# A recommendation tower: part of a lane sum moved from VectorE to a second accumulating DMA

**Profiler page.** How to read it: one execution, slowest core, us unless ns; L and a number is a source line. 1 busy time by engine, 2 the same in 40 slices (tenths; PEclk the granted TensorE clock), 3 DMA queues, 4 the chain that set the end, 5 groups by cost and what they waited for, 6 DMA issues and landing times.

```text
span 2333.2 us, 44072 instructions
## 1 busy us (share of the span) xinstructions
PE 2194.5 (94%) x9008; PEld 1654.7 (71%) x9008; DVE 2035.6 (87%) x5496; ACT 1801.6 (77%) x6415; POOL 1033.6 (44%) x929
## 2 busy tenths in 40 slices
PE   0689999999999999999999999999999999999999
PEld 0467777777777777777777777777777777777766
DVE  1389999999999999999999999999999999999992
ACT  0368888878888887888788888878887888888784
POOL 7524545354454545444454445445444444544110
PEclk9999999999999999999999999999999999999999
DMA  3467777777777777777777777777777777777650
GB/s 89 109 148 167 167 153 166 166 156 156 165 168 157 157 167 167 149 167 166 159 153 169 167 151 163 167 165 149 169 159 162 153 169 169 150 165 167 136 103 1
DMA packets 142322, 355.19 MB, mean 152 GB/s; under 512 B 30557, under 2 KB 41737, under 8 KB 141241
## 3 DMA queue, kind: packets, MB, share of 16 engines
q0 software_dynamic: 57664, 206.71, 47.8%
q1 hardware_dynamic: 84374, 146.58, 21.8%
q10 hardware_dynamic: 84, 0.14, 0.0%
HBM read 124.88 MB, written 8.66 MB: 57 GB/s over the span
## 4 chain that ended last, share of the span: by engine, by line
PE 78%; DVE 12%; issue 4%; POOL 2%; SPq 1%; DMA 1%; DVEq 1%; ACT 0%; ACTq 0%
PE parts L925 20%; PE parts L926 20%; PE parts L927 20%; PE x_sum L889 14%; DVE lanes L809 5%; POOL rows L401 2%; DVE p_sum L676 1%; DVE folded L706 1%; DVE relu_sum L714 1%; PE turned L873 1%; DVE pairs L643 1%; DMA other<-spread_from 1%; PE parts L956 1%; PE x_sum L882 1%; PE parts L958 1%
## 5 line engine op out<-in xcount | busy, mean ns | idle before, releaser
L925 PE MATMUL parts<-w_high,x_high 128*128 128x512 f32 (+1 forms) x2560 | 1156.9, 452 | 57.0 <-DVE lanes L809 53.1
L548 ACT ACTIVATE lanes<-parts,act_fields 128x128 f32<-128x128 f32 x3072 | 880.1, 399 | 279.3 <-PE parts L927 275.8
L809 DVE SCALAR_TENSOR_TENSOR lanes<-parts,dve_fields,lanes 128x128 f32<-128x128 f32 x3328 | 948.0, 341 | 132.5 <-PE parts L927 124.7
L926 PE MATMUL parts<-w_low,x_high 128*128 128x512 f32 (+1 forms) x2560 | 990.6, 387 | 0.0
L927 PE MATMUL parts<-w_high,x_low 128*128 128x512 f32 (+1 forms) x2560 | 990.4, 387 | 0.0
L548 ACT ACTIVATE scaled<-parts,act_fields 128x128 f32<-128x128 f32 x3072 | 848.6, 409 | 125.6 <-PE parts L927 123.4
L401 POOL DMA_INDIRECT rows<-tbl,idx x650 | 780.4, 1201 | 200.7 <-issue 199.4
L429 POOL DMA_DIRECT2D lanes<-scaled x256 | 248.0, 969 | 1007.9 <-ACT scaled L548 982.4
L925 PEld LDWEIGHTS parts<-w_high,x_high 128*128 128x128 f32 x2560 | 481.9, 188 | 266.1 <-DVE lanes L809 117.7
L926 PEld LDWEIGHTS parts<-w_low,x_high 128*128 128x128 f32 x2560 | 482.7, 189 | 170.7 <-issue 90.8
L927 PEld LDWEIGHTS parts<-w_high,x_low 128*128 128x128 f32 x2560 | 481.3, 188 | 96.7
(11 more groups left out here) (101 smaller groups left out, 670.3 us busy)
## 6 DMA issues: line engine op xcount, KB each, us to landing
lanes<-scaled POOLq DMA_DIRECT2D x256, 768.0 KB, 6.4
other<-spread_from SPq DMA_DIRECT2D x384, 234.0 KB
one<-spread_from SPq DMA_DIRECT2D x64, 234.0 KB
rows<-tbl,idx POOLq DMA_INDIRECT x650
spread_from<-fields_t SPq DMA_DIRECT2D x64, 132.0 KB
other<-spread_from SPq DMA_DIRECT2D x64, 88.0 KB
rest<-rest SPq DMA_DIRECT2D x63, 70.0 KB
rest<-rest_low SPq DMA_DIRECT2D x63, 70.0 KB
```

The lines of the kernel that those rows point to most:

```text
L548: last_one = nc.scalar.activation(into, parts[:, g % BANKS, S2 * j:S2 * (j + 1)], ACT.Copy, scale=act_fields[:, m, i:i + 1])
L809: nc.vector.scalar_tensor_tensor(out=into, in0=part, scalar=scale, in1=into if made else b2_rows[:], op0=ALU.mult, op1=ALU.add).then_inc(t ...
L925: nc.tensor.matmul(into, high, w2_high[:, w], start=True, stop=False)
L926: nc.tensor.matmul(into, high, w2_low[:, w], start=False, stop=False)
```

**Old kernel.**

- time, median of 3 runs (lowest to highest): 2334.82 us (2330.69 to 2337.01)
- profiled execution: its own time, its span: 2335.02 us, 2333.2 us
- busy: TensorE, VectorE, ScalarE, GpSimd: 94%, 87%, 77%, 44% of the span
- granted TensorE clock, mean: 0.994 of full speed
- steady part, 1000 to 1500 us: TensorE, VectorE, ScalarE, GpSimd busy: 488.53, 462.59, 407.61, 238.19 us
- the same: share of the DMA engines busy: 0.75
- products into `lanes` (VectorE), first and last start: 93.1 and 2262.4 us (ScalarE's first: 91.3)
- accumulating DMA of a slab: size, issue on GpSimd, issue to landing: 768 KB, 969 ns, 6.4 us (median; 5.7 to 10.4)

**Computes.**

```python
def _cin_layer(x0, xk, W, b):                      # 39 fields, 16 dims, 128 maps
    out = jnp.einsum('bhd,bmd,shm->bsd', xk, x0, W) + b[None, :, None]
    return jax.nn.relu(out)
x1 = _cin_layer(x0, x0, W1, b1)
x2 = _cin_layer(x0, x1, W2, b2)
p1 = x1.sum(axis=-1)
p2 = x2.sum(axis=-1)
z = jnp.concatenate([p1, p2], axis=-1)
h = jnp.concatenate([z, dense_ctx], axis=1)
h = jnp.maximum(h @ W_top1 + b_top1, 0.0)
h = jnp.maximum(h @ W_top2 + b_top2, 0.0)
y = h @ W_top3
```

**Patch.** A second accumulating DMA a slab, issued by GpSimd behind the next slab's large one, adds lanes 0 to 2 of the twelve summed lanes onto lanes 9 to 11. VectorE waits for it and then folds lanes 9 to 13 onto 4 to 8, and 6 to 8 onto 3 to 5; three lanes a dim are left, and two steps a quarter over all four dims fold those to one. The folds of a slab start three slabs behind its products; before it was two. The table of places is rewritten for eleven steps a quarter in place of fourteen.

```diff
--- before.py
+++ after.py
@@ -56,8 +56,9 @@
 HALF = NA // 2 * GROUP * S2
 D_LANES = 2
 LANES = HALF // S2 + D_LANES
-LEVELS = 3
-FOLDS = LEVELS * QDIMS + 2
+MORE = 3 * S2
+LEVELS = 2
+FOLDS = LEVELS * QDIMS + 3
 
 
 
@@ -83,8 +84,8 @@
 FIRST_X1_AT = (2, 2)
 X1_AT = (1, 4)
 SPLIT_AT = (2, 1)
-FOLD_AT = {(0, 3): [6], (0, 6): [7], (0, 9): [8], (1, 1): [9], (1, 3): [10], (1, 6): [11], (1, 9): [12],
-           (2, 1): [13], (2, 3): [0], (2, 6): [1], (2, 9): [2], (3, 3): [3], (3, 6): [4], (3, 9): [5]}
+FOLD_AT = {(0, 3): [2], (0, 6): [3], (1, 3): [4], (1, 6): [5], (2, 3): [6], (2, 6): [7, 8], (2, 9): [9],
+           (3, 1): [10], (3, 3): [0], (3, 6): [1]}
 P1_AT = (1, 9)
 P2_AT = (3, 9)
 AHEAD = 3
@@ -172,7 +173,7 @@
         x1_low = sb("x1_low", [P, 2, QCOLS], f32r)
         scaled = sb("scaled", [P, 2, HALF])
         lanes = sb("lanes", [P, QDIMS, LANES * S2])
-        folded = sb("folded", [P, QDIMS, 2 * S2])
+        folded = sb("folded", [P, QDIMS, 3 * S2])
         relu_sum = sb("relu_sum", [P, QDIMS, S2])
         p1_sum = sb("p1_sum", [P, QCOLS])
         p1_t = sb("p1_t", [P, BATCH])
@@ -268,6 +269,8 @@
         terms_added = sem("terms_added")
         halves_added = [sem(f"halves_added_{d}") for d in range(QDIMS)]
         halves_begun = sem("halves_begun")
+        more_begun = sem("more_begun")
+        more_added = [sem(f"more_added_{d}") for d in range(QDIMS)]
         fold_step = sem("fold_step")
         p2_made = sem("p2_made")
         p2_turned = sem("p2_turned")
@@ -429,6 +432,13 @@
                 nc.gpsimd.dma_start(lanes[:, d, 0:HALF], scaled[:, d % 2, :],
                                     accum_op=ALU.add).then_inc(halves_added[d], 16)
 
+            def add_more(t, q, d):
+
+                pool.wait_ge(halves_added[d], t * (16 * QUARTERS) + 16 * (q + 1))
+                pool.sem_inc(more_begun)
+                nc.gpsimd.dma_start(lanes[:, d, HALF - MORE:HALF], lanes[:, d, 0:MORE],
+                                    accum_op=ALU.add).then_inc(more_added[d], 16)
+
             def tile(t, first=False, last=False):
                 for q in range(QUARTERS):
                     for d in range(QDIMS):
@@ -440,6 +450,12 @@
                             pool.wait_ge(idx_copied, t + 3)
                             pool.wait_ge(fields_copied, (t + 2) * 2)
                         add_halves(t, q, d)
+                        if d:
+                            add_more(t, q, d - 1)
+                        elif q:
+                            add_more(t, q - 1, QDIMS - 1)
+                        elif not first:
+                            add_more(t - 1, QUARTERS - 1, QDIMS - 1)
                         if i < LAST_SLAB and not last:
 
                             for f in range(FIRST_TABLES + LAST_TABLES * i // LAST_SLAB,
@@ -454,6 +470,7 @@
             with nc.Fori(1, TILES - 1, engines=[pool.engine], hint_back_edge=True) as t:
                 tile(t)
             tile(TILES - 1, last=True)
+            add_more(TILES - 1, QUARTERS - 1, QDIMS - 1)
 
             pool.wait_ge(gathered, TILES * 16 * FIELDS + 16 * FIRST_TABLES)
 
@@ -688,22 +705,19 @@
                     d, level = divmod(step, LEVELS)
                     if level == 0:
 
-                        dve.wait_ge(halves_added[d], t * (16 * QUARTERS) + 16 * (q + 1))
+                        dve.wait_ge(more_added[d], t * (16 * QUARTERS) + 16 * (q + 1))
                         dve.wait_ge(terms_added, (t * SLABS + QDIMS * q + d) * D_TERMS + D_TERMS)
-                        half = LANES // 2 * S2
-                        nc.vector.tensor_tensor(out=lanes[:, d, 0:half], in0=lanes[:, d, 0:half],
-                                                in1=lanes[:, d, half:2 * half], op=ALU.add).then_inc(fold_step, 1)
-                    elif level == 1:
-                        dve.wait_ge(fold_step, base + step)
-                        nc.vector.tensor_tensor(out=lanes[:, d, S2:4 * S2], in0=lanes[:, d, S2:4 * S2],
-                                                in1=lanes[:, d, 4 * S2:7 * S2], op=ALU.add).then_inc(fold_step, 1)
+                        nc.vector.tensor_tensor(out=lanes[:, d, 4 * S2:9 * S2], in0=lanes[:, d, 4 * S2:9 * S2],
+                                                in1=lanes[:, d, 9 * S2:14 * S2], op=ALU.add).then_inc(fold_step, 1)
                     else:
                         dve.wait_ge(fold_step, base + step)
-                        nc.vector.tensor_tensor(out=folded[:, d, :], in0=lanes[:, d, 0:2 * S2],
-                                                in1=lanes[:, d, 2 * S2:4 * S2], op=ALU.add).then_inc(fold_step, 1)
-                elif step == LEVELS * QDIMS:
+                        nc.vector.tensor_tensor(out=folded[:, d, :], in0=lanes[:, d, 3 * S2:6 * S2],
+                                                in1=lanes[:, d, 6 * S2:9 * S2], op=ALU.add).then_inc(fold_step, 1)
+                elif step < LEVELS * QDIMS + 2:
+                    lane = step - LEVELS * QDIMS + 1
                     dve.wait_ge(fold_step, base + step)
-                    nc.vector.tensor_tensor(out=folded[:, :, 0:S2], in0=folded[:, :, 0:S2], in1=folded[:, :, S2:2 * S2],
+                    nc.vector.tensor_tensor(out=folded[:, :, 0:S2], in0=folded[:, :, 0:S2],
+                                            in1=folded[:, :, S2 * lane:S2 * (lane + 1)],
                                             op=ALU.add).then_inc(fold_step, 1)
                 else:
                     dve.wait_ge(fold_step, base + step)
@@ -836,7 +850,7 @@
                                 make_top_low(*TOP_LOW_AT[q, d, g])
                             if (d, g) in FOLD_AT:
                                 for step in FOLD_AT[d, g]:
-                                    if step < 2 * LEVELS:
+                                    if d == QDIMS - 1 and step < LEVELS:
                                         fold(step, t, q)
                                     elif not (first and q == 0):
                                         fold(step, *((t, q - 1) if q else (t - 1, QUARTERS - 1)))
@@ -849,7 +863,7 @@
             tile(TILES - 1, last=True)
             keep_p2_low(0)
             keep_p2_low(1)
-            for step in range(LEVELS * 2, FOLDS):
+            for step in range(LEVELS, FOLDS):
                 fold(step, TILES - 1, QUARTERS - 1)
             keep_p2(TILES - 1)
             make_top_low("wt2", 0)
```

**Forecast.** TensorE was taken to set the pace at about 8.1 to 8.2 us a slab, losing time to VectorE's late products. 2335 us less 72 of the relief, nothing for the transfer, gave 2263 us, range 2232 to 2325.

**Outcome.** Change in run time: -0.94%.

The changed kernel takes 2310.06 us (median of 5 runs, 2307.39 to 2315.33) against 2334.46 us (median of 5, 2328.82 to 2337.01) for the kernel before: ratio 0.9906, 95% interval 0.9884 to 0.9928. That is 24.4 us, where 72 were forecast; the time lies above the middle of the stated range and inside it.

What follows compares the result with a forecast made beforehand.

Steps and rivals of the forecast that it cites:

- VectorE's relief: VectorE's folds in each slab: shorter and fewer folds take 509 ns less a slab, 130 us in all.
- What of it TensorE was waiting for: TensorE's waits for VectorE's products: of 130 us saved, 53 us by recorded idle, up to 97 by pitch; 72 taken.
- a pitch of 8.1 us a slab: TensorE's steady slab: matmuls, pair sums and transposes need about 8.1 to 8.2 us, against 8.48 us really taken.
- The price of the second transfer: GpSimd's software DMA queue: second sum lands about 9 us after the large one's issue begins, wanted after 11; nothing subtracted.
- 10 to 19 points of DMA share: DMA engines: three more lanes a slab add 10 to 19 points to a share of 75%.
- The rival by waits: Follow-up experiments' theory B: folds' new places make ScalarE wait (45.0 us), so the relief is worth little; no chance given.
- The strongest way to the other side: Near-saturated DMA engines land second sums 2 to 4 us late; 0.2 us a slab lost, 2385 us; slower 0.14.

Runs made afterwards that it cites:

- the five kernels with the whole second transfer: The changed kernel (2310.06 us), and it with gathers one slab earlier (2295.52), fourth dim's second fold earlier (2308.24), sum of p1 earlier (2307.26), gathers and p1 earlier (2289.55).

**Why the prediction was right in direction and three times too large.**

- **VectorE's relief.** The prediction took 509 ns a slab, 130 us in all, off VectorE by the lengths of its folds. VectorE's folds together became 129 us shorter. Right.
- **What of it TensorE was waiting for.** Of these 130 us the prediction counted 72, between the 53 us recorded as TensorE's idle time and 97 us by a pitch of 8.1 us a slab. Its own terms for the pitch add up to 8.19 us (6.73 for the products, 1.29 for the matmuls on pair products, 0.17 for the rest), which gives 74 us in place of 97. With the second transfer left out (so that three lanes are missing from the sum) and everything else of the change kept, the kernel took 2281.81 us against 2334.46: 52.7 us. This term was mis-sized by 19 us. The shortest slabs of the traces (8.93, 7.32, 7.03 and 9.38 us for the four slabs of a quarter) give 8.17 us for the pitch; the kernel before ran 135.21 us a tile of 16 slabs, so some 4.6 us a tile, 73 in all, was the most there was, and the forecast took nearly all of it. The relief leaves 1.2 us a tile: 0.78 in slab 14 (slabs counted from 0), where the products of field pairs, the sum of p1 and the split of x1 meet on VectorE, and 0.33 in slab 7.
- **The price of the second transfer: the step that failed.** The prediction asked whether the new sums land before VectorE wants them, found that they do, and put the transfer down at nothing. They did land in time but for 13.5 us of waits, 6.4 of them behind the last slab. But the transfer cost 28.2 us (2310.06 against 2281.81 us), and that is the main cause of the shortfall: 28.2 of the 47.6 us between forecast and result, the other 19 being the term above. In the main loop it was not the sums that came late, but the other work of the same queue: the gathered embedding rows. The last gather of a tile took 6.5 us from the end of its issue to landing with the second transfer and 5.2 before (means of 14 tiles). They used to land 1.4 us before VectorE wanted them; now they landed 1.2 us later, and VectorE was ready 1.5 us sooner after the issue: 1.0 us sooner already in the kernel without the transfer, by its own relief, the rest because GpSimd issues the gathers later. VectorE waited 1.3 us for them in each tile, TensorE stood still behind it, and slabs 6 and 7 of a tile together took 18.13 us against 16.75 without the transfer, 1.4 us of the 1.65 us that a tile of the main loop lost.
- **It is the volume.** With the transfer at 16 of its 384 elements in each partition, and its issue, its waits and the queue's number of packets kept, the kernel took 2284.65 us, and the waits for rows were gone. The prediction's 10 to 19 points of DMA share were right (0.75 to 0.90). What it left out is what those points do to the other transfers: the software queue went from 47.8% to 61.2% of the engines' time, and the rows landed 1.2 us later. The Trainium skill, "DMA: Bandwidth & Descriptors", section "Two DMAs through the same engine are not ordered", says that within one queue of one DMA engine descriptors start in order. The traces do not contradict it, since gathers issued behind more bytes landed 1.2 us later, but they do not show the order itself. The Trainium skill, "DMA: Bandwidth & Descriptors", section "Issuing engines are not separate DMA queues", says that DMAs issued by different engines run on the same 16 DMA engines and interleave. One transfer of this case agrees: `other<-pairs`, issued by SyncE behind the last slab, let TensorE go on 4.0 to 4.2 us after the end of its issue in the five kernels with the whole second transfer, and after 3.4 us in the three others. It is one event in each kernel, but it speaks against a delay in GpSimd's queue alone; how much of the gathers' 1.2 us is waiting in that queue and how much the load of the engines stays open.
- **Where it lies.** The profiled executions with and without the second transfer are 31.3 us apart (spans 2313.3 and 2282.0 us): 23.2 us in tiles 1 to 14, 3.5 us up to the end of tile 0, and 6.4 us behind the start of the last slab, less 1.8 us in the last tile up to there. Gathering the rows one slab earlier, with the transfer whole, brought 14.5 us back (2295.52 us), 1.33 us a tile, so 19 of the 23 us of the main loop are the late rows. What lengthens tile 0 was not tried; the 6.4 us at the end go with a fall of TensorE's clock, told below.
- **The rival by waits falls.** The largest new wait of the profile but one was ScalarE's on a fold, 45.0 us. Moving that fold brought it to 0.6 us and the time from 2310.06 to 2308.24 us. It was slack, and the new places of the folds are not what kept the saving small.
- **The strongest way to the other side** (the second sums come late and VectorE stands still, 2385 us) did not come: ahead of the last two folds 13 waits for a second sum are recorded, none over 0.9 us.
- **The range.** The measured time lies inside 2232 to 2325 us because the range was wide; nothing in the sum stood for what brought it there.

**What to carry to other kernels.**

When work moves from an engine to a DMA queue, price it by the other transfers that run beside it: list them, how long before their use each lands, and compare that slack with the delay to be expected. Count, too, that a relieved engine asks for its data sooner. Here the rows had 1.4 us of slack in each tile; they landed 1.2 us later and were wanted 1.5 us sooner after their issue. Moving those gathers one slab earlier in the program gave back half of what the transfer cost. Take the ceiling of a saving from the shortest repetitions of a stage, by position in the loop, and not from all of it; and test a large new wait before believing it: 45.0 us of ScalarE's waits cost under 2 us here, 17.8 us of VectorE's stood behind about 19.

**What the runs showed of the hardware.**

The kernels differ at the end as well. Behind the main loop TensorE's granted clock fell to half, from 2.4 to 1.2 GHz, for 7 to 14 us in the kernel before and in the five kernels with the whole second transfer, and did not fall in the two kernels whose second transfer was missing or small. First the changed kernel, then the one without the transfer, each for 20 us behind the last slabs (busy, granted clock, DMA share, GB/s):

```profile
2240.00:2260.00 20.00, 18.16 (x44) 0.66 0.41 67
```

```profile
2215.00:2235.00 20.00, 18.61 (x71) 1.00 0.28 47
```

That is 44 matmuls against 71 in the same time. From the first matmul of the dense tower to the transposes behind its first part the changed kernel took 15.1 us and the kernel without the transfer 8.8, and this difference of 6.3 us is nearly all of what the end lost (82.1 against 75.7 us from the last slab's start).

TensorE had been busy through the main loop in both. Between the loop and the tower it paused twice, the second time for a transfer. The changed kernel:

```profile
2240.65 0.50 PE L970 MATMUL parts<-other,one 128*128 128x512 f32 x1 [1.26 <-DVE lanes L823]
...
2242.81 0.79 PE L989 MATMUL parts<-other,rest 48*128 48x512 f32 x1 [1.19 <-DMA other<-pairs]
```

The kernel without the second transfer:

```profile
2215.82 0.50 PE L963 MATMUL parts<-other,one 128*128 128x512 f32 x1 [1.25 <-DVE lanes L816]
...
2217.35 0.49 PE L982 MATMUL parts<-other,rest 48*128 48x512 f32 x1 [0.57 <-DMA other<-pairs]
```

In all five kernels with the whole transfer the pauses were 1.2 to 1.3 and 1.1 to 1.5 us, and the clock fell; in the two others 1.25 and 0.6 us, and it did not. So the longer second pause may be what the transfer did to the clock. But in the kernel before, the pauses were 1.5 and 0.3 us, together no longer than in the kernel without the transfer, and there the clock fell too. Why it falls in one and not in the other is not shown, and whether the 6.3 us are the transfer's own stays open.
